# Moving GpSimd's quantising of feed-forward weights behind a head's first scalings and first addition

## The diff under test

The quantising of a head's piece is called after the second scaling, the splitting of the key weights, the first accumulating DMA and the first addition, and no longer ahead of the first scaling. The wait for the thresholds moves with it.

```diff
                 weights(h)
                 if h > 0:
                     add_sums(h - 1)
-                if h == 1:
-                    pool.wait_ge(thresholds, 2)
-                if 0 < h < LAST:
-                    quantise(h)
                 for u in by_dma(h):
                     scale_unit(h, u)
                     if u == BY_DMA[1]:
                         later_weights(h)
                     if u != BY_DMA[0]:
                         add_by_dma(h, u)
                         add_scaled(h, u - 1)
+                    if u == BY_DMA[1]:
+                        if h == 1:
+                            pool.wait_ge(thresholds, 2)
+                        if 0 < h < LAST:
+                            quantise(h)
```

## The computation

```python
scores = jnp.einsum('bhqd,bhkd->bhqk', q, k) / jnp.sqrt(jnp.float32(D_HEAD))
probs = jax.nn.softmax(scores, axis=-1)
values = jnp.einsum('bhqk,bhkd->bhkd', probs, v)
out = jnp.einsum('bsf,fh->bsh', values.transpose(0, 2, 1, 3).reshape(b, s, -1), w_o)

def _bit_quant(w):
    scale = jnp.maximum(jnp.mean(jnp.abs(w)), 1e-8)
    w_ternary = jnp.clip(jnp.round(w / scale), -1.0, 1.0)
    return w + jax.lax.stop_gradient(w_ternary - w)

x = x + _layernorm(attention(_layernorm(x)))
h = jax.nn.gelu(jnp.einsum('bsd,fd->bsf', _layernorm(x), _bit_quant(w1)) + b1, approximate=False)
x = x + _layernorm(jnp.einsum('bsf,df->bsd', h, _bit_quant(w2)) + b2)
```

## The kernel as it stood

| what | value |
|---|---|
| time, median of 3 runs | 1252.71 us (1252.7 to 1253.16) |
| the profiled execution | 1252.76 us |
| its span in the profile | 1251.0 us |
| granted TensorE clock, of full speed | 1.0 |
| TensorE matmul busy | 1229.3 us (98%) |
| GpSimd busy | 1063.3 us (85%) |
| VectorE busy | 1013.1 us (81%) |
| ScalarE busy | 974.6 us (78%) |
| chain of waits | TensorE 94%, VectorE 3%, ScalarE 2% |

### Its profile

One profiled execution on the slowest core, in us unless ns is written; L12 is line 12 of the kernel. 1 busy time (PEld: TensorE's weight loads), 2 busy tenths in 40 slices (PEclk: granted clock), 3 DMA queues, 4 the chain that ended last, 5 costly groups with the idle time before them and its releaser, 6 DMA issues.

```text
span 1251.0 us, 18374 instructions
## 1 busy us (share of the span) xinstructions
PE 1229.3 (98%) x6320; PEld 1002.1 (80%) x6320; DVE 1013.1 (81%) x2246; ACT 974.6 (78%) x1505; POOL 1063.3 (85%) x664
## 2 busy tenths in 40 slices
PE   8899999999999999999999999999999999998998
PEld 6677878788787878787887878787887878787998
DVE  6888878788887988888888888788888879787453
ACT  6787888787877878787878878787878888784664
POOL 5599999889988998998989899989898888683664
PEclk9999999999999999999999999999999999999999
DMA  4473727365563636373654636263655545564001
GB/s 118 100 154 76 146 50 152 73 129 106 104 127 75 135 72 134 70 148 76 129 106 96 127 75 135 59 143 77 124 106 107 119 81 110 111 151 140 9 26 35
DMA packets 69829, 128.45 MB, mean 103 GB/s; under 512 B 34732, under 2 KB 55084, under 8 KB 57064
## 3 DMA queue, kind: packets, MB, share of 16 engines
q0 software_dynamic: 14800, 103.82, 40.8%
q1 hardware_dynamic: 54936, 23.46, 7.3%
HBM read 21.23 MB, written 6.41 MB: 22 GB/s over the span
## 4 chain that ended last, share of the span: by engine, by line
PE 94%; DVE 3%; ACT 2%; issue 1%; DMA 1%; POOL 0%; SPq 0%; POOLq 0%; DVEq 0%
PE ps_s L639 60%; PE ps_x L639 29%; PE ps_s L743 4%; DVE qmax L1289 1%; ACT probs L1052 1%; DMA wk_raw<-in_w_qk 1%; PE ps_s L704 0%; DVE stats L1192 0%; POOL rstd L434 0%; SPq L328 0%; DVE acc L1524 0%; ACT probs L975 0%; PE ps_s L876 0%; ACT pool_sum L1061 0%; ACT probs L1061 0%
## 5 line engine op out<-in xcount | busy, mean ns | idle before, releaser
L1289 DVE TENSOR_REDUCE qmax<-ps_s 128x1 f32<-128x512 f32 x1024 | 684.9, 686 | 150.2 <-PE ps_s L639 149.2
L1052 ACT ACTIVATE probs<-ps_s,negmax 128x1024 f32<-128x1024 f32 x512 | 567.3, 1115 | 208.6 <-DVE negmax L1293 208.4
L523 POOL TENSOR_TENSOR pool_sum<-probs,pool_sum 128x2048 f32<-128x2048 f32 x95 | 462.2, 4866 | 15.5 <-ACT probs L1061 15.5
L639 PE MATMUL ps_s<-k_hi,q_hi 128*128 128x512 f32 x1024 | 408.1, 398 | 9.2 <-ACT probs L1052 8.4
L639 PE MATMUL ps_s<-k_lo,q_hi 128*128 128x512 f32 x1024 | 399.9, 391 | 0.0
L639 PE MATMUL ps_s<-k_hi,q_lo 128*128 128x512 f32 x1024 | 399.3, 390 | 0.0
L639 PEld LDWEIGHTS ps_s<-k_hi,q_hi 128*128 128x128 f32 x1024 | 192.1, 188 | 77.1 <-ACT probs L1052 32.1
L639 PEld LDWEIGHTS ps_s<-k_hi,q_lo 128*128 128x128 f32 x1024 | 192.3, 188 | 42.0
L639 PEld LDWEIGHTS ps_s<-k_lo,q_hi 128*128 128x128 f32 x1024 | 192.5, 188 | 35.4
L509 POOL TENSOR_SCALAR probs<-probs,rinv 128x2048 f32<-128x2048 f32 x95 | 202.6, 2132 | 15.6 <-DVE rinv L1304 15.4
L1061 ACT ACTIVATE probs<-probs,rinv 128x2048 f32<-128x2048 f32 x95 | 190.9, 2009 | 0.0
(11 more groups left out here) (190 smaller groups left out, 1947.2 us busy)
## 6 DMA issues: line engine op xcount, KB each, us to landing
dma_sum<-probs POOLq DMA_DIRECT2D x95, 1024.0 KB, 7.0
w_quantised<-quantised POOLq DMA_DIRECT2D x12, 296.0 KB, 3.0
wk_raw<-in_w_qk SPq DMA_DIRECT2D x16, 128.0 KB, 2.7
wq_raw<-in_w_qk SPq DMA_DIRECT2D x16, 128.0 KB, 2.5
wv_raw<-in_w_v SPq DMA_DIRECT2D x16, 128.0 KB, 7.7
wo_raw<-in_w_o SPq DMA_DIRECT2D x16, 128.0 KB, 7.4
ffn_raw<-in_w SPq DMA_DIRECT2D x8, 256.0 KB, 3.1
out<-acc SPq DMA_DIRECT2D x7, 256.0 KB, 2.1
```

Source lines behind the costliest of these rows:

```text
L523: pool.tensor_tensor(pool_sum[:, :], probs[:, buffer(h, u), :], pool_sum[:, :], ALU.add).then_inc(pool_added, 1)
L639: ins = pe.matmul(ps, a, b, start=first and i == 0, stop=last and i == n - 1)
L1052: act.activation(probs[:, buffer(h, r), j * PAIR:(j + 1) * PAIR], score_pair(h, r, j), ACT.Exp, bias=negmax[:, r % 2:r % 2 + 1], scale=1.0 ...
L1289: dve.tensor_reduce(qmax[:, r % 2, bank:bank + 1], score_bank(h, r, bank), AX_X, ALU.max).then_inc(qmax_done, 1)
```

## Forecast, written ahead of the run

TensorE was taken to set the pace in the heads' stage, with GpSimd nearly as full. Some 0.6 us of stall in each of 14 heads, about 8 us on 1252.7 us, gave 1260.5 us, range 1253.5 to 1271.

## Timing with the edit

The kernel now needs 0.72% more time.

The changed kernel takes 1261.3 us (median, 1259.64 to 1264.72) against 1252.7 us (1251.92 to 1253.16): 1.0072 times as long, 95% interval 1.0062 to 1.0082. Its profiled execution, the shortest of its six, took 1259.64 us with a span of 1257.8 us, 6.8 us more than before, at a granted TensorE clock of 1.0.

What follows compares the result with a forecast made beforehand.

Steps and rivals of the forecast that it cites:

- TensorE sets the pace and the joined sum is where the engines meet: Heads' stage: TensorE repeats every 69.4 us, idle nowhere between 110 and 930 us; GpSimd hands over `dma_sum` once a head.
- Two waits keep GpSimd from using the gap: GpSimd, where 7.33 us of quantising stood: scalings await TensorE's `dma_sum` read (by 455 us), addition awaits ScalarE's unit 2 (463.55).
- Almost all of the 7.3 us of quantising that moves away leaves idle time: GpSimd before the first addition: it began at 463.9 before, ScalarE allows 463.55, so almost all 7.3 us becomes idle.
- The waits for accumulating DMAs vanish: GpSimd after the change: the old order's waits for accumulating DMAs should vanish, as GpSimd is late and the store lies elsewhere.
- A round of one scaling, DMA issue and addition takes 7.78 us, and the joined sum comes 3.3 us later: GpSimd after quantising: four rounds of 7.78 us put the last addition at 510.0 instead of 506.70, the joined sum at 523.4.
- Some 0.6 us of stall in each of 14 heads, about 8 us in all: TensorE at the joined sum: slack used up, signal delay leaves some 0.6 us stall in each of 14 quantising heads, about 8 us.
- the other case: GpSimd's accumulating DMAs: if their waits lasted instead of vanishing, they would add 1 us a head.
- Buffers, tail and clock don't change: Whole kernel: buffers for the exponentials keep over 5 us of slack; tail and clock should not change.
- 3 us of slack in every head: Old order, joined sum: GpSimd has it ready at 520.05 us, TensorE reads it at 523.30, weight load 0.4 us earlier.

## Review

### Why the prediction of a slower kernel was right

The main cause of the loss: with the quantising behind the first addition, GpSimd first idles about 2.3 us in each quantising head (1 to 14) until ScalarE has scaled unit 2, which that addition takes, and does the 7.33 us of quantising after that. Its round, over TensorE's read of the joined sum (`dma_sum`) and ScalarE's scaling back to the next joined sum, is then 69.5 us even when nothing else waits, against TensorE's 69.40. No room is left, so that the waits for accumulating DMAs, which some of the rounds have, show in the time, and the joined sum comes too late for TensorE by 0.1 to 1.6 us in most of these heads, half a microsecond on average. Shown by one edit: with the quantising ahead of that addition, all else of the change kept, the kernel took 1252.38 us against 1251.83 before (ratio 1.0004), where the full change took 1261.3 against 1252.7. GpSimd waited 17.3 us for accumulating DMAs there, more than the 14.0 us with the full change, and nothing was lost; its rounds with hardly any wait took 67.3 to 67.4 us.

Point by point:

- *TensorE sets the pace and the joined sum is where the engines meet.* Held. TensorE's busy time is 1229.3 us in both kernels, and its weight loads waited for the joined sum in 14 places, before in none.
- *Two waits keep GpSimd from using the gap: TensorE's read of `dma_sum` and ScalarE's scaling of unit 2.* Both appeared, 1.30 and 2.30 us in a head at mid-kernel. The second ends last and sets the round: the first addition starts 9.71 to 9.73 us after TensorE's read in all 14 rounds. With the second wait filled by the quantising, the first grew to 1.3 to 3.6 us a head and the time was that of before.
- *Almost all of the 7.3 us of quantising that moves away leaves idle time.* Too much. It was 3.20 + 2.31 = 5.5 us in the first quantising head and 3.6 us in the later ones. The step reckoned from a GpSimd whose joined sum is ready 3 us ahead of TensorE's read; once the joined sum is late, it reaches the first scaling later and waits less there.
- *The waits for accumulating DMAs vanish.* This step failed. They shrank, in heads 1 to 14 from 35.4 to 7.8 us, and what was left cost most of the time: without them a round from one joining to the next takes 69.47 to 69.58 us (four rounds), with them up to 71.0.
- *A round of one scaling, DMA issue and addition takes 7.78 us, and the joined sum comes 3.3 us later.* Held: 7.76 us (485.21 to 492.97). The joining started 7.86 us ahead of the read before (515.44 and 523.30) and 4.65 us after (451.36 and 456.01 in a head of the new order), so 3.2 us of lead went.
- *Some 0.6 us of stall in each of 14 heads, about 8 us in all.* The total came out by two errors that offset each other, so its closeness is luck. The regular stall was put too high: it is 0.1 us (69.47 to 69.58 against 69.40). TensorE's read starts 4.65 us after the joining starts and so 0.05 us after its end, and a joining 3.3 us later than 515.44 gives a read at 523.4 instead of 523.30; the prediction had 0.6 us between them. The DMA waits were put at nothing, or at 1 us a head in the other case: they are 0.6 us a head. In the profiled execution, from the first read of a joined sum to the last, it is 1032.55 us against 1025.18 before, 7.4 us more. Of these 6.0 us lie in the seven rounds in which GpSimd waited at the issue of an accumulating DMA (once with no releaser in the profile) and 1.0 us in the first round, which also holds such a wait; the rest is small. The median time rose by 8.6 us; the profiled execution was the shortest of six.
- *Buffers, tail and clock don't change.* Held in the changed kernel, where the granted clock is 1.0. It would not have held for a larger stall: with 2.1 us more work per head in the new order the kernel took 1297.55 us, 2.6 us a head more; TensorE's granted clock then fell to half around 6 of 13 joined sums, which made 10.7 us of the 40.5 that lie between the two profiled executions, and ScalarE waited 15.4 us for accumulating DMAs to free buffers.

The loss is that of a closed loop and not of the place of the store among the DMAs: with 1.8 us of the quantising left out at the new place the kernel took 1253.69 us (ratio 1.0016), most of the loss regained and nothing beyond it.

One belief behind the prediction did not stand: that the old order has 3 us of slack in every head. With 2.1 us more of GpSimd's work at the old place the kernel took 1257.81 us (ratio 1.0045). GpSimd is 3 us ahead there, but of the 2.1 us a head only 1.7 found room: its waits for VectorE shrank by 10.5 us in all and those for ScalarE by 9.9, but those for the accumulating DMAs only by 3.5 (38.1 us against 41.6). The old order is near its edge too.

### What to carry to other kernels

When two engines hand over in both directions once per round, write down the time round that loop: work that is put behind a wait adds its full length to it, work put ahead of the wait fills it. Check which of several waits ends last, for an earlier one may grow for nothing. And tell a lead (how early a result is, once) from room (by how much the producer's round is shorter than the consumer's): only room pays for more work in every round. Room also takes up the waits that come in some rounds only; a loop without room shows each of them.

### What the runs showed of the hardware

In the changed kernel with 2.1 us more of GpSimd's work per head, TensorE lost half its clock after an idle gap of 2.28 us that followed 16 matmuls of the column sums: granted clock 1.00 up to 469 us, 0.79 in the next microsecond, then 0.50. An idle gap does not bring it each time. The clock fell around 6 of 13 joined sums, behind gaps of 2.05 to 4.13 us, and stayed at 1.00 at the other 7, with gaps of 1.45 to 2.85 us; one of these, ahead of the read at 542.90 us, was 2.28 us long as well. In the changed kernel itself a stall of 1.50 us at the same place left it at 1.00:

```profile
596.00:597.00 1.00, 0.13 (x4) 0.10 (x8) 0.00 (x0) 1.00 (x3) 0.81 (x1) 1.00 0.00 0
597.00:598.00 1.00, 1.00 (x9) 0.16 (x2) 0.00 (x0) 0.30 (x2) 0.00 (x0) 1.00 0.00 0
```

At the lower of the two levels (1.2 GHz) matmuls of 128x512 started 0.42 us apart, at the higher (2.4 GHz) 0.23 us:

```profile
471.95 0.63 PE L643 MATMUL ps_s<-k_lo,q_hi 128*128 128x512 f32 x1
472.37 0.63 PE L643 MATMUL ps_s<-k_hi,q_lo 128*128 128x512 f32 x1
...
473.59 0.39 PE L643 MATMUL ps_s<-k_hi,q_hi 128*128 128x512 f32 x1
473.82 0.39 PE L643 MATMUL ps_s<-k_lo,q_hi 128*128 128x512 f32 x1
```

The Trainium skill, page "TensorE: Matmul & The Clock Gate", Part 1, states for a start-to-start distance at 512 columns 426.7 ns when the array is cold and 215.7 ns when it is warm; the cold figure agrees with this trace, the warm one is 5% below its 0.23 us.

GpSimd's additions have durations of 4.9 us, but the next instruction starts 4.60 us after them (488.37 and 492.97 us in the changed kernel); the sums above go by starts. The Trainium skill, page "Perfetto Trace Analysis", section "GPSIMD Engine Instruction", advises to time GpSimd by the start-to-start spacing of consecutive instructions, and the traces here bear that out.
